# Depthwise taps on VectorE, each as two operations on the two halves of a chunk

### What does this kernel compute?

```python
h = relu(bn(conv1x1(x, w_pw1))) * mask_dilate      # 48 -> 288 channels
h = h * vector                                     # keeps 144 of 288 channels per image
h = relu(bn(dwconv3x3(h, w_dw))) * mask            # depthwise, 9 taps
h = h * vector
h = bn(conv1x1(h, w_pw2)) * mask                   # 288 -> 48 channels
return x + h
```

### What was edited?

Each tap of a DVE unit becomes two operations, m = 0 for the first four rows of the chunk and m = 1 for the last four, 128 x 384 elements each. They are issued in the order tap 1 m 0, tap 1 m 1, tap 2 m 0, and so on. Each waits for the operation two places before it, which wrote its half. The last half of tap 8 counts up `acc_done`; all other halves count up `chain`, 15 per unit in place of 7.

```diff
                     for tap in these:
-                        if tap > 1:
-                            dve.wait_ge(chain, (TAPS - 1) * (D + d) + tap - 1)
-                        a = rows(acc[d % 4][:])
-                        nc.vector.scalar_tensor_tensor(a, window(h1d[d % 2], tap), par(D_UNITS[s], TAP + tap), a, ALU.mult,
-                                                       ALU.add).then_inc(acc_done if tap == TAPS else chain, 1)
+
+                        for m in range(2):
+                            if tap > 1:
+                                dve.wait_ge(chain, (2 * TAPS - 1) * (D + d) + 2 * (tap - 2) + m + 1)
+                            a = rows(acc[d % 4][:])[:, m]
+                            last = tap == TAPS and m == 1
+                            nc.vector.scalar_tensor_tensor(a, window(h1d[d % 2], tap)[:, m], par(D_UNITS[s], TAP + tap), a,
+                                                           ALU.mult, ALU.add).then_inc(acc_done if last else chain, 1)
```

### What did one profiled run look like?

How to read it: one execution, slowest core, us unless ns; L and a number is a source line. 1 busy time by engine, 2 the same in 40 slices (tenths; PEclk the granted TensorE clock), 3 DMA queues, 4 the chain that set the end, 5 groups by cost and what they waited for, 6 DMA issues and landing times. The chain is left out here.

```text
span 1778.2 us, 43899 instructions
## 1 busy us (share of the span) xinstructions
PE 1623.9 (91%) x16562; PEld 1218.2 (69%) x16562; DVE 1385.7 (78%) x2200; ACT 1273.6 (72%) x2343; POOL 80.3 (5%) x138
## 2 busy tenths in 40 slices
PE   2999999999999999999999676468999999999996
PEld 2999999999999999999999522134333333333332
DVE  2777777777777777777777455865999999999996
ACT  1888888888888888888888544804666666666663
POOL 2000000000000000000000000000000000000000
PEclk9999999999999999999999899657999999999998
DMA  6566656565666666565666598910333333333333
GB/s 198 133 176 162 166 158 165 156 167 156 167 174 165 163 161 165 158 166 156 166 172 169 185 381 332 406 40 25 76 74 77 74 75 75 75 73 77 75 76 70
DMA packets 96779, 261.55 MB, mean 147 GB/s; under 512 B 21960, under 2 KB 27996, under 8 KB 96604
## 3 DMA queue, kind: packets, MB, share of 16 engines
q1 hardware_dynamic: 86680, 224.58, 42.4%
q0 software_dynamic: 9376, 35.40, 9.7%
q10 hardware_dynamic: 644, 0.49, 0.1%
HBM read 131.75 MB, written 89.80 MB: 125 GB/s over the span
## 5 line engine op out<-in xcount | busy, mean ns | idle before, releaser
L266 PE MATMUL gates<-state,w_high 64*128 64x384 f32 x4608 | 504.9, 337 | 0.0
L1382 DVE SCALAR_TENSOR_TENSOR acc<-h1d,wt,acc 128x768 f32<-128x768 f32 x480 | 483.3, 1017 | 25.9 <-ACT acc L1293 12.7
L266 PEld LDWEIGHTS gates<-state,w_high 64*128 64x128 f32 x4608 | 417.1, 185 | 0.0
L1160 PE MATMUL psd<-h1p,wt 64*64 64x384 f32 x3456 | 300.9, 487 | 11.3 <-ACT h2p L1325 11.3
L266 PE MATMUL gates<-x_both,w_high 64*128 64x384 f32 x2304 | 237.5, 338 | 35.3 <-DVE w_low L382 35.3
L266 PE MATMUL gates<-state,w_low 64*128 64x384 f32 x2304 | 267.8, 337 | 0.0
L1160 PEld LDWEIGHTS psd<-h1p,wt 64*64 64x64 f32 x3456 | 126.1, 132 | 186.7 <-issue 172.6
L266 PEld LDWEIGHTS gates<-x_both,w_high 64*128 64x128 f32 x2304 | 207.6, 186 | 35.2 <-issue 35.2
L319 ACT ACTIVATE sig_f<-gates 48x384 f32<-48x384 f32 x384 | 187.0, 487 | 37.7 <-PE gates L266 32.9
L266 PEld LDWEIGHTS gates<-state,w_low 64*128 64x128 f32 x2304 | 208.8, 185 | 0.0
L413 DVE TENSOR_TENSOR h_new<-sig_o,tanh_c 128x384 f32<-128x384 f32 x192 | 107.2, 559 | 122.2 <-ACT tanh_c L337 122.2
(11 more groups left out here) (138 smaller groups left out, 1549.1 us busy)
## 6 DMA issues: line engine op xcount, KB each, us to landing
x_taps<-x_both SPq DMA_DIRECT2D x192, 195.5 KB, 3.1
x_raw<-x_steps SPq DMA_DIRECT2D x192, 192.0 KB, 3.2
h_rows<-h_new SPq DMA_DIRECT2D x192, 192.0 KB, 2.7
h_in<-h_rows SPq DMA_DIRECT2D x48, 768.0 KB, 6.2
x_last<-x_both SPq DMA_DIRECT2D x192, 98.0 KB, 2.9
x_in<-x_parts SPq DMA_DIRECT2D x24, 768.0 KB, 8.6
out<-y SPq DMA_DIRECT2D x48, 336.0 KB, 5.3
out<-z POOLq DMA_DIRECT2D x48, 336.0 KB, 5.7
```

Source lines behind the costliest of these rows:

```text
L266: return nc.tensor.matmul(gates[p][d][:, m, 0:NH], w[own, n, m, :], moving[own], start=start, stop=stop)
L1160: mm = nc.tensor.matmul(psd[64 * m:64 * m + 64, i, 0:NH], wt[own, to:to + 64], h1[own, dy + 4 * m:dy + 4 * m + 4, dx:dx + W], start=(tap = ...
L1382: nc.vector.scalar_tensor_tensor(a, window(h1d[d % 2], tap), par(D_UNITS[s], TAP + tap), a, ALU.mult, ALU.add).then_inc(acc_done if tap == ...
```

### How long did it take before?

| what | value |
|---|---|
| time, median of 3 runs (lowest to highest) | 1782.24 us (1781.21 to 1783.23) |
| the profiled execution's own time | 1780.0 us |
| its span | 1778.2 us |
| mean granted TensorE clock of the span | 0.969 |
| 1240 to 1760 us: PE busy | 503.03 of 520 us |
| 1240 to 1760 us: DVE busy | 507.21 of 520 us |
| 1240 to 1760 us: ACT busy | 316.83 of 520 us |
| 1240 to 1760 us: granted TensorE clock | 1.00 |
| chain that ended last: DVE acc (line 1382), DVE z (line 1391), issue | 25%, 3%, 3% of the span |

### What happened to the run time?

Slower: a run takes 0.75% more time than it did.

The kernel with halves takes 1795.35 us (median of 4 runs, 1792.66 to 1796.98) against 1781.72 us of the kernel before beside it: ratio 1.0075, 95% interval 1.0057 to 1.0092. It is slower by 13.6 us, where a gain of about 6 us was forecast; the time lies outside the range. The span of the profiled execution is 1793.2 us, 15.0 us more than before.

The account below looks back on a forecast made before the run. The prediction took PE, busy 503 of 520 us, to become the limit at once. Fewer PE waits for DVE (-5 us) and shorter taps at the end (-0.9 us) gave about -6 us of 1782.2: 1776.5 us, range 1771 to 1781.5.

Parts of the forecast that it names:

- alternation hides the dependence: DVE taps: waiting for the operation two places back takes out the 0.12 us of each dependent handover, 31 per chunk.
- the size of a half: DVE taps: independent operations of 384 elements start 0.47 us apart and last 0.56 us, so a tap costs 0.94 us.
- 43 us less for DVE: DVE over 12 chunks: about 3.6 us less per chunk, 43 us in all, most of which can't reach the end.
- The named other side: DVE: a half with a wait can't overlap the one before, 0.59 us each, about 1845 us; slower had chance 0.07.
- TensorE (PE) caps what a faster DVE can give: PE, 1240 to 1760 us: becomes the limit at once; of its 6.3 us waiting for DVE, about 5 us is gained.
- the last unit's eight taps: End of the kernel: these taps still stand on the path and shrink by 8 x 0.115 = 0.9 us.

### Why was the prediction wrong?

**The main cause.** VectorE (DVE) sets the time of this stage, and each of its tap operations carries a fixed price of about 0.13 us beside its columns. Cutting every tap in two pays that price twice. A tap as two halves takes 2 x 0.529 = 1.06 us, as much as a whole tap that waits for the one before it (1.05 us), and more than one that doesn't have to (0.935 us). Of the 40 taps of a chunk (8 rows of the image), 31 were of the first kind and gained nothing; 9 (the last tap of each of five units, and the four taps in front of an eviction) were of the second kind, since what followed them didn't need them, and these lost 0.12 us each. The sum for DVE was 31 x 1.05 + 9 x 0.935 + 4 x 0.928 (evictions) = 44.7 us per chunk before and 80 x 0.529 + 4 x 0.928 = 46.0 us after. The traces bear the sums out: an eviction comes again in the next chunk after 44.74 us before (1506.50 and 1551.24 us) and after 46.04 us with halves (1504.38 and 1550.42 us). Twelve times the 1.3 us is about 16 us; the spans of the two traces differ by 15.0 us, the medians by 13.6 us.

**Step that held: alternation hides the dependence.** The forecast put a dependent handover at 0.12 us and said that waiting for the operation two places back takes it away. With the halves issued four of one half and then four of the other, so that most wait for the operation just before, such a half came 0.65 us after the last in place of 0.53, and the program took 1887.2 us. The Trainium skill, "VectorE: DVE Perf Modes", section The DRAIN you can't avoid, reports that eight `tensor_copy` operations took as long with a semaphore after each as with one after the last alone. The traces here, of another operation, differ: 0.53 us without and 0.65 us with a wait on the operation before, 0.935 and 1.05 us for whole taps, and the measurement decides.

**Step that failed: the size of a half.** The forecast took 0.47 us for 384 columns from two `tensor_tensor` rows of the recurrence, and applied it to a `scalar_tensor_tensor` whose scalar, the weight, is read per partition from SBUF (the on-chip memory). A half took 0.529 us. With a plain add in the tap's place (the weight left out), or with a constant as the scalar, the same halves started 0.47 us apart and the program took 1772.8 and 1774.0 us. So 0.06 us of the fixed price belongs to the read of that scalar. A difference of 0.06 us in 0.53 turned 43 us less for DVE into 16 us more.

The rows held a warning: 0.47 us for a half is just half of the 0.935 us of a whole tap that doesn't wait, which leaves nothing for a fixed price per operation, and the forecast gave no reason for that. The trace of the kernel before also has the tap's own form at a second size, once, near the start of the program: a `scalar_tensor_tensor` of 256 columns with a scalar read per partition, and the next operation starts 0.40 us after it.

```profile
34.69 0.48 DVE L382 SCALAR_TENSOR_TENSOR w_low<-w_raw,kinds,w_part 128x256 fp32r<-128x256 f32 x1
35.09 0.55 DVE L355 CAST x_both<-x_raw 128x768 fp32r<-128x768 f32 x1
```

On a straight line between 0.40 us at 256 columns and 0.935 us at 768 columns, 384 columns cost 0.53 us. That is an estimate from a single row of 256 columns, but it is what the halves then took.

**The named other side.** The forecast's way to a slower kernel was that a half couldn't overlap the one before it, 0.59 us each and 1845 us in all. This was not what happened: a half lasts 0.60 us and starts 0.53 us after the last, so they do overlap. The kernel got slower with the overlap working. (The sum of that way was off too: it took all 40 taps of a chunk for dependent, and with the 9 that are not, the same prices give about 6 us more per chunk and 1855 us.)

**Step that held when it was put to the test: TensorE (PE) caps what a faster DVE can give.** With plain adds DVE needs 80 x 0.06 = 4.8 us less per chunk than with the weighted halves, 41.2 us in place of 44.7 before the change, and the program gains only 7.9 us against the kernel before (ratio 0.9956). In the 520 us from 1240 to 1760 us no matmul of PE then waits for DVE, DVE waits 32.7 us for its input, and the chain of work that ended last runs through PE (27% of the span, DVE 1%). A chunk takes 44.49 us (evictions at 1501.24 and 1545.73 us), although DVE needs only 41.2. The forecast of 1776.5 us was nearly the time of this kernel, 1772.8 us, and not of the one that was built. (One small term was off without effect: the last unit's eight taps have six dependent handovers, so 0.7 us and not 0.9.)

### What carries over to other kernels?

Before cutting an operation to hide a wait, take the price of the small operation from the same form (operation, operands, source of the scalar), because a second fixed price of 0.13 us eats a hidden handover of 0.12 us. By these prices alternation would pay where it adds no operations, with chains that are there anyway; that was not tried. Where a second engine is busy 503 of 520 us, its own waits for the first one are about the gain to expect: 6.3 us of waits here, and 7.9 us gained with plain adds, although DVE needed some 42 us less.

### What was not expected of the hardware?

A scalar operand that is read per partition costs VectorE 0.06 us per operation (0.53 us against 0.47 us from start to start at 384 columns with a constant, all else equal). And the start-to-start price of such an operation, 0.13 us and about 1.05 ns per column, held from 192 to 768 columns; at 192 and 384 columns it was the same for an operation whose wait was already met and for one with no wait at all.
